# A graph-attention and graph-convolution kernel: third group of each block divided, end of the first stage reordered

**Profile.** One profiled execution on the slowest core, in us unless ns is written; L12 is line 12 of the kernel. 1 busy time (PEld: TensorE's weight loads), 2 busy tenths in 40 slices (PEclk: granted clock), 3 DMA queues, 4 the chain that ended last, 5 costly groups with the idle time before them and its releaser, 6 DMA issues. The chain is left out here.

```text
span 6333.6 us, 103877 instructions
## 1 busy us (share of the span) xinstructions
PE 4779.4 (75%) x19579; PEld 2479.1 (39%) x19579; DVE 2971.8 (47%) x8393; ACT 1536.1 (24%) x5110; POOL 4552.1 (72%) x4760
## 2 busy tenths in 40 slices
PE   7577777777777777888788887886777777777776
PEld 6333333333333353444444444443333333333333
DVE  5666666666666663333333333333444444444443
ACT  3222222222222241111111111111222222222222
POOL 2577777777777747777777777776777777777775
PEclk9788888888888858888888888887888888888888
DMA  7444444444444464444444444443444444444443
GB/s 217 125 131 133 131 132 132 132 132 133 130 133 132 130 194 123 124 125 123 125 123 125 124 125 125 125 125 103 130 132 130 130 131 130 130 132 131 130 132 106
DMA packets 470937, 832.58 MB, mean 131 GB/s; under 512 B 158357, under 2 KB 298082, under 8 KB 470882
## 3 DMA queue, kind: packets, MB, share of 16 engines
q0 software_dynamic: 226480, 627.90, 34.9%
q1 hardware_dynamic: 199984, 165.11, 8.9%
q10 hardware_dynamic: 44418, 38.94, 2.0%
HBM read 773.37 MB, written 58.13 MB: 131 GB/s over the span
## 5 line engine op out<-in xcount | busy, mean ns | idle before, releaser
L734 POOL DMA_INDIRECT work<-table,idx x4689 | 4459.3, 951 | 1598.1 <-issue 1300.0
L1107 PE MATMUL wide<-work,hots 128*64 128x256 f32 (+1 forms) x9378 | 2934.4, 467 | 787.2 <-DMA work<-table,idx 568.4
L1107 PEld LDWEIGHTS wide<-work,hots 128*64 128x64 f32 x9378 | 1434.0, 165 | 2010.8 <-issue 1482.1
L1733 DVE TENSOR_TENSOR sums<-sums,wide 128x128 f32 x782 | 225.7, 289 | 2040.1 <-PE wide L1123 1909.5
L840 ACT ACTIVATE group_sums<-wide 64x256 f32<-64x256 f32 (+1 forms) x1173 | 445.3, 380 | 1928.6 <-PE wide L1112 1917.5
L1112 PE MATMUL wide<-heads 64*64 64x256 f32 (+1 forms) x2346 | 871.4, 456 | 0.0
L1720 DVE TENSOR_SCALAR hots<-wide,rel_cols,heads 128x64 f32<-128x64 f32 x3126 | 812.2, 338 | 102.3 <-DVE sums L1733 99.7
L1123 PE MATMUL wide<-ident,group_sums 64*128 64x64 f32 x2346 | 383.1, 243 | 131.6 <-ACT group_sums L840 107.7
L1112 PEld LDWEIGHTS wide<-heads 64*64 64x64 f32 x2346 | 246.2, 147 | 578.1 <-issue 578.1
L1549 DVE TENSOR_TENSOR work<-work,wide 128x1024 f32<-128x1024 f32 x391 | 465.6, 1219 | 9.4 <-ACT wide L866 1.3
L1123 PEld LDWEIGHTS wide<-ident,group_sums 64*128 64x128 f32 x2346 | 231.4, 137 | 430.0 <-issue 414.8
(11 more groups left out here) (209 smaller groups left out, 2941.7 us busy)
## 6 DMA issues: line engine op xcount, KB each, us to landing
heads<-table SPq DMA_DIRECT2D x1173, 64.0 KB
work<-table,idx POOLq DMA_INDIRECT x4689
heads<-rel_flat SPq DMA_DIRECT2D x130, 192.0 KB, 3.3
table<-work SPq DMA_DIRECT2D x48, 264.0 KB, 2.1
table<-heads ACTq DMA_DIRECT2D x129, 96.0 KB
heads<-table SPq DMA_DIRECT2D x129, 96.0 KB, 2.5
out<-heads ACTq DMA_DIRECT2D x129, 96.0 KB
work<-in_x SPq DMA_DIRECT2D x48, 256.0 KB, 3.0
```

Source lines behind the costliest of these rows:

```text
L734: pool.indirect_dma_start(gathered(blk.slot, widths[r])[0:blk.rows, c, 0:row_widths[r]], None, tables[r], bass.IndirectOffsetOnAxis(ap=idx ...
L1107: mm = pe.matmul(banks[2 + half][0:WINDOW, 0:widths[r]], hot[blk.slot][0:rows, c * WINDOW:(c + 1) * WINDOW], gathered(blk.slot, widths[r]) ...
L1733: dve.tensor_tensor(win, win, new, ALU.add).then_inc(R[r]["added"], 1)
```

**Old kernel.**

- time, median of 3 runs: 6334.61 us (6331.67 to 6338.67)
- profiled execution, its own time: 6335.45 us
- its span: 6333.6 us
- granted TensorE clock, mean over the span: 0.829
- TensorE matmul busy: 4779.4 us (75%)
- VectorE busy: 2971.8 us (47%)
- ScalarE busy: 1536.1 us (24%)
- GpSimd busy: 4552.1 us (72%)
- GpSimd, gathers of all stages (line 734): 4459.3 us in 4689 of them, 951 ns each; 1598.1 us idle just before them

**Reference program.**

```python
# layer 0: attention
h = einsum('ni,hio->hno', x, W)
attn_src, attn_dst = (h * a_src).sum(-1), (h * a_dst).sum(-1)
e = leaky_relu(attn_src[:, src] + attn_dst[:, dst], 0.2)
e = exp(e - max(e))
p = e / (segment_sum(e.T, dst, N)[dst].T + 1e-10)
out = segment_sum(p * h[:, src], dst, N) + x
x = layernorm(x + out)
# layer 1: two convolutions, gcn(x, W, b) = segment_sum(w * (x @ W)[src], dst, N) + b
g = gcn(x, W1, b1)
y = leaky(gcn(leaky(concat(g, x[root])), W2, b2))
out = leaky(concat(y, g[root]) @ Wl + bl)
x = layernorm(x + out)
```

**Change tried.**

- Third group: the first two chunks of a block's third group are summed at the end of the block's own step; the other two chunks and the self edges stay where they were, in the next block's step after the matmul of the maximum.
- x has six buffers in place of four.
- The window bases that are taken from the destinations are spread over the partitions by a store to DRAM and a load back, in place of 13 matmuls of one row ahead of batch 42.
- The source and destination rows are turned to columns in quads of four between the last batches (39 to 42 and 46 to 49), into two banks, in place of after the last batch. The two weights' rows are turned right after the last batch, ahead of the turned maxima, and copied by ScalarE in place of VectorE.
- Of the region that has to be zero before the attention stage, all but the two weight stages is cleared before the weights' store has landed.

Semaphores that the change renames or merges are left out of the diff.

```diff
         pair_of_batches(TURNS - 1, stages)
 
     T0, T1 = 2, 4
-    X0, ROWS0, ROWS1 = 4, 3, 5
-    BASE_AT = 41
+    X0, ROWS0, ROWS1 = 6, 3, 5
+    IDX_AT, REL_AT = 39, 46
     PARTS0 = [(0, 28), (28, 44), (44, FULL_TILES // T0 + 2)]
...
         base_raw = take(GROUPS).bitcast(I32)
         base_f = take(ROWT * P // GROUP)
         self_from, self_to = take(GROUPS), take(GROUPS)
-        base_wide = take(ROWT * P)
+        base_wide, base_cols = take(ROWT * P), take(ROWT)
 
         take = carve(work)
         w0 = take(KB * XW).rearrange("p (k f) -> p k f", k=KB)
...
             sp.dma_start(rel_flat.rearrange("(p f) -> p f", p=P), rel16).then_inc(w_saved, 16)
             store_part(len(PARTS0) - 1)
 
-            sp.wait_ge(cols_done, COLS2)
+            sp.wait_ge(stage_done, 2 * QUADS)
             sp.dma_start(w_cols, w_stage).then_inc(w_saved, 16)
             sp.dma_start(fv_cols, fv_stage).then_inc(w_saved, 16)
             sp.wait_ge(w_saved, 48)
...
                 pool.memset(rows[P - 32:P, :], 0.0).then_inc(heads_zero, 1)
             pool.wait_ge(heads_zero, HEADS_ZERO - 1)
             pool.memset(heads[:, STAGED:N], 0.0).then_inc(heads_zero, 1)
+            pool.wait_ge(base_done, 3)
+            pool.dma_start(base_flat.rearrange("(o f) -> o f", o=1), base_wide[0:1, :]).then_inc(base_in, 16)
             pool.wait_ge(w_scattered, 16 * 2)
             scatter(1, w_scattered, *weights)
+            pool.wait_ge(base_in, 16)
+            pool.dma_start(base_cols, base_flat.rearrange("(p k) -> p k", k=ROWT)).then_inc(base_in, 16)
             pool.wait_ge(w_scattered, 16 * 4)
             pool.wait_ge(heads_zero, 4)
             load_rows(w_rows_in, (flat_w, w_rows), (flat_fv, fv_rows))
...
             act.wait_ge(consts_ok, N_CONSTS)
             act.wait_ge(cols_done, QUADS)
             first_idx(0)
+            act.wait_ge(rows_f, 3)
+            for j, stage in enumerate((w_stage, fv_stage)):
+                for quad in range(QUADS):
+                    n = min(4, ROWT - 4 * quad)
+                    act.wait_ge(cols_turned, (2 + j) * QUADS + quad + 1)
+                    act.activation(stage.rearrange("p (c k) -> p k c", k=ROWT)[:, 4 * quad:4 * quad + n, :],
+                                   banks[quad % 4][:, 0:n * P].rearrange("p (k e) -> p k e", e=P), ACT.Copy).then_inc(stage_done, 1)
             act.wait_ge(packing, CHECKED)
             act.wait_ge(scattered, 16 * 4)
             act.wait_ge(w_scattered, 16 * 4)
             act.activation(sums[:, 0:4 * RW], zero_win[:, 0:1].broadcast_to((P, 4 * RW)), ACT.Copy).then_inc(sums_zero, 1)
-            act.wait_ge(cols_done, COLS1)
 
             def write_iota():
-                act.wait_ge(cols_done, COLS2)
+                act.wait_ge(stage_done, 2 * QUADS)
                 act.activation(iota_p, iota_f[:, :], ACT.Copy).then_inc(iota_ok, 1)
 
             def copy_group(r, blk, q):
...
                 mm.then_inc(p0_mm, 1)
             for bt in FIRST[0:2]:
                 turn_x(bt)
-            pe.wait_ge(w0_ok, 1)
-
-            def turn_cols(nth, rows):
-
-                for quad in range(QUADS):
-                    at_least(pe, cols_done, nth * QUADS + quad - 3)
-                    for i, k in enumerate(range(4 * quad, min(4 * quad + 4, ROWT))):
-                        mm = pe.transpose(banks[quad % 4][:, i * P:(i + 1) * P], rows[:, k * P:(k + 1) * P], ident[:, :])
-                    mm.then_inc(cols_turned, 1)
+            pe.wait_ge(w0_step, 2 * KB + 2)
+
+            def turn_quad(rows, quad, bank):
+
+                for i, k in enumerate(range(4 * quad, min(4 * quad + 4, ROWT))):
+                    mm = pe.transpose(banks[bank][:, i * P:(i + 1) * P], rows[:, k * P:(k + 1) * P], ident[:, :])
+                mm.then_inc(cols_turned, 1)
 
             for bt in FIRST:
                 mm_x(bt)
                 if bt.b + 2 < len(FIRST):
                     turn_x(FIRST[bt.b + 2])
-                if bt.b == BASE_AT:
-
-                    pe.wait_ge(consts_ok, N_CONSTS)
-                    pe.wait_ge(base_done, 3)
-                    for k in range(ROWT):
-                        mm = pe.matmul(banks[7][:, k:k + 1], base_wide[0:1, :].rearrange("o (p k) -> o k p", k=ROWT)[:, k, :],
-                                       ones[0:1, 0:1], start=True, stop=True)
-                    mm.then_inc(base_mm, 1)
+                for nth, rows, at in ((0, src_f, IDX_AT), (1, dst_f, REL_AT)):
+                    quad = bt.b - at
+                    if 0 <= quad < QUADS:
+                        pe.wait_ge(rows_f, nth + 1)
+                        at_least(pe, cols_done, nth * QUADS + quad - 1)
+                        turn_quad(rows, quad, 6 + quad % 2)
 
             pe.wait_ge(p0_row, len(FIRST))
-            pe.wait_ge(rows_f, 1)
-            turn_cols(0, src_f)
-            pe.wait_ge(base_done, 6)
+            pe.wait_ge(base_done, 7)
             for j, row in enumerate((self_from, self_to)):
                 pe.matmul(banks[4 + j][:, 0:GROUPS], ones[0:1, :], row[0:1, :], start=True, stop=True).then_inc(base_mm, 1)
-            pe.wait_ge(rows_f, 2)
-            turn_cols(1, dst_f)
-
+            pe.wait_ge(w_rows_in, 16 * 4)
+            for j, rows in enumerate((w_rows, fv_rows)):
+                for quad in range(QUADS):
+                    at_least(pe, stage_done, (j - 1) * QUADS + quad + 1)
+                    turn_quad(rows, quad, quad % 4)
+            pe.wait_ge(cols_done, 2 * QUADS)
             pe.wait_ge(span_step, 7)
             for j in (0, 1):
                 pe.transpose(banks[6][0:1, j * P:(j + 1) * P], worst[:, j:j + 1], ident[:, :]).then_inc(span_turned, 1)
-            pe.wait_ge(w_rows_in, 16 * 4)
-            turn_cols(2, w_rows)
-            turn_cols(3, fv_rows)
-            pe.wait_ge(cols_done, COLS2)
+            pe.wait_ge(stage_done, 2 * QUADS)
 
             def pick(blk, q):
 
...
                     pe.wait_ge(adst_group, blk.group + q + 1)
                     pe.sem_inc(adst_done, 1)
 
-            def sum_group(r, blk, q):
+            def sum_chunks(r, blk, q, chunks):
 
                 half, rows = (blk.slot + q) % 2, blk.rows
-                at_least(pe, R[r]["group_copied"], blk.group + q - 1)
-                for c in range(q * GROUP, q * GROUP + blk.sizes[q]):
+                for c in chunks:
                     mm = pe.matmul(banks[2 + half][0:WINDOW, 0:widths[r]], hot[blk.slot][0:rows, c * WINDOW:(c + 1) * WINDOW],
                                    gathered(blk.slot, widths[r])[0:rows, c, :], start=(c == q * GROUP), stop=False)
+
+            def sum_head(r, blk, q):
+
+                at_least(pe, R[r]["group_copied"], blk.group + q - 1)
+                sum_chunks(r, blk, q, range(q * GROUP, q * GROUP + EARLY_CHUNKS))
+
+            def sum_tail(r, blk, q):
+
+                half, rows = (blk.slot + q) % 2, blk.rows
+                sum_chunks(r, blk, q, range(q * GROUP + EARLY_CHUNKS, q * GROUP + blk.sizes[q]))
                 if r == 0 and q == 0:
                     pe.wait_ge(self_scaled, blk.b + 1)
                     pe.sem_inc(waited, 1)
                 mm = pe.matmul(banks[2 + half][0:WINDOW, 0:widths[r]], hot_self[blk.slot][:, q * WINDOW:(q + 1) * WINDOW],
                                self_rows(blk.slot, widths[r])[:, q, :], start=False, stop=True)
                 mm.then_inc(R[r]["group_done"], 1)
+
+            def sum_group(r, blk, q):
+
+                sum_head(r, blk, q)
+                sum_tail(r, blk, q)
 
             def turn_group(r, blk, q):
 
...
                     pe.sem_inc(waited, 1)
                     pe.matmul(max_col, minus_ones[0:1, :], run_max[s][0:1, 0:1], start=True, stop=True).then_inc(max_wide, 1)
                 if last:
-                    q = len(last.sizes) - 1
-                    pe.wait_ge(scaled, last.group + q + 1)
-                    sum_group(0, last, q)
+                    sum_tail(0, last, len(last.sizes) - 1)
                 ahead = len(nxt.sizes) if nxt else 0
                 if blk:
                     pe.wait_ge(R[0]["hot_ready"], blk.b + 1)
                 sum_scaled(1)
                 for q in range(len(blk.sizes) - 2 if blk else 0):
                     turn_group(0, blk, q)
+                if blk:
+                    q = len(blk.sizes) - 1
+                    pe.wait_ge(scaled, blk.group + q + 1)
+                    sum_head(0, blk, q)
 
             def attend_windows():
                 first = full_block(0, 0)
...
                 dve.wait_ge(p0_split, at + 5)
                 dve.tensor_tensor(piece[2], left, piece[1], ALU.subtract).then_inc(p0_split, 1)
 
-            split_part(0)
-
             dve.wait_ge(packing, W_PACKED)
             dve.memset(base_f[0:1, :], 0.0).then_inc(base_done, 1)
             dve.wait_ge(rows_in, 16 * 6)
             dve.wait_ge(base_done, 1)
```

(71 more changed lines are left out.)

**Effect.** The kernel now needs 1.1% less time.

The changed kernel takes 6262.35 us (6260.71 to 6263.29) against 6334.4 us; the ratio is 0.9885, 95% interval 0.9868 to 0.9903. So it is faster by 72 us. The forecast direction was right; the gain is a third more than the 55 us of the sum, and the time lies at the lower end of the range, 6262 us.

A forecast was written before the change was run, and what follows sets the result against it. GpSimd's gathers, one every 1.25 us, were taken to set the pace. 28 us from the first stage and long wait plus 27 us in attention gave 55 us, so 6280 us, range 6262 to 6306.

The forecast's parts named there:

- the 55 us of the sum: Whole kernel: predicted gain, 28 us from the first stage and long wait plus 27 us from attention; later stages unchanged.
- The long wait (25.4 us): GpSimd's wait when the 24 gathers filling both slots are issued before the first block is summed; claimed to go.
- the base matmuls and their slow clock: First stage: base matmuls and the slow clock they leave were claimed to stretch one ScalarE gap to 9.92 us.
- the small waits: Attention stage: GpSimd waiting for TensorE to free a slot, 58.3 us in 95 waits, about 30 us beyond the usual.
- the term of 27 us: Attention stage: gain counted from dividing the third group, which frees its slot last, out of about 30 us.
- 1.9 us of matmuls: Attention: half of the third group's eight matmuls (3.79 us) move to where TensorE idled 2.22 us before the maximum.
- The strongest way to the other side: Attention: early half delays the maximum's transpose every block, costing 249 us less 28, about 6555 us; chance of slower 0.03.

**Why the forecast had the right direction and too small a gain.**

The main cause of the outcome: GpSimd's gathers, one every 1.25 us, set the pace of the attention stage, and the change takes away its waits for sums that came late. The 73.9 us of the span are 32.0 us at the stage's beginning, 40.9 us along its 131 blocks (37.2 in small late starts, 3.7 in gathers that took less time), and 1.0 us elsewhere. The sum of 55 us was short by 18: by 4 at the beginning and by 14 along the blocks: 10 of late starts, 7.8 of which the profile did not put down to TensorE, so that they were left out of the sum, and 3.7 of the gathers' own time. That is the step that failed most.

**That GpSimd's waits are what can be won: right.** Its gathers took 4459.3 us busy before and 4453.6 after; the idle time in front of them fell by 76 us.

**The long wait (25.4 us) goes, and 3 us with it, 28 us in all: right in mechanism, short by 4.** The first block's scores were put at 193 us and came at 190.3, after 221.7 before. The wait shrank to 1.8 us, and the first gather started 8.4 us earlier, not 3. With the weights turned last again, and still copied by ScalarE, the scores came at 204.1, with the whole clear late again at 200.5 (some 2.5 us of each are an earlier difference of the traces): the way of the weights and the clear were both real terms. But the forecast moved the weights' copies to ScalarE, and what counted was the order of the turns: with the weights last the first loads came 14.1 us after the verdict on the windows, as before the change (14.4), against 2.1 in the changed kernel.

**That the base matmuls and their slow clock were what the batches lost: wrong, and this is the step that failed in the first stage, although its total came out near.** The forecast gave six x buffers no worth. The last batch's copy started 13.0 us earlier, but the 9.92 us stall of the base matmuls was only exchanged for one of 8.61 us, where TensorE waits for the subtraction of the bases and then multiplies at the slower clock (3.83 us for 2.00, at a granted clock of 0.50). With four buffers put back the last copy started at 171.8 in place of 156.3 us and the first gather at 183.6 in place of 168.2. With four buffers, the old order of the weights and the old clear, the 25th gather started at 239.5 us, as with the old first stage (231.8 in the kernel before, 238.5 with only the third group divided): by themselves the bases by DRAM and the columns between the batches brought nothing that shows. Whether six buffers alone would have brought as much in the kernel before is open.

**That the third group frees its slot last and its division ends the small waits: right; the term of 27 us was mis-sized, it measured 40.9.** The forecast took only the waits that the profile puts down to TensorE, 58.3 us in 95 less 0.30 each, 30 us, and called 27 of it gain. Every late start (over 0.32 us idle before a gather) was at the first gather of a third group, also the 26 with 7.8 us that the profile put down to "issue" and not to TensorE: 38.3 us in all, of which 1.1 were left. With the change but the third group whole the stretch from the 25th gather to the last took 1980.2 us, as before (1978.9); with the division alone 1939.1, as after (1938.0). The remaining 3.7 us are gathers that took longer than the usual 0.95 us; why they became fewer is open.

**That 1.9 us of matmuls, half of a third group's, move ahead: right in size.** From the end of the maximum's matmul to the end of the third group it took 4.47 us in the mean of 129 blocks before and 2.38 in the mean of 128 after, 2.1 us less. The clock made single blocks differ: in the mean it took 1.7 us where the four matmuls left behind the maximum (the late half) ran at full clock, and 3.0 where they ran at half clock. The Trainium skill says in TensorE: Matmul & The Clock Gate, Part 1: The HAM clock gate, that the throttled state is the default and that activity releases it. The trace agrees where the early half stood right ahead of the maximum's transpose: in all 21 such blocks the late half ran at full clock, 0.28 us a matmul. In the other 107 it did so in 37, ran at half clock in 52 and in between in 18. Over the whole stage the granted clock was 0.83 before and 0.80 after, so a share of the clock in the gain is not shown.

**The strongest way to the other side, priced at 249 us, that the early half in TensorE's queue delays every maximum: it happens in one block of six, and costs nothing that shows.** In 21 of 128 blocks the transpose of the maximum came over 0.1 us after its operand was ready, up to 1.89 us, behind the early half; before, it came 0.06 us after it. But in these blocks the third group still ended earlier than before, and the late starts left in the stage are 1.1 us in all. The rival priced the delay as if the path of the maximum set the pace in every block; the pace is GpSimd's.

The Trainium skill, Perfetto Trace Analysis, Optimization Strategy, advises to look for gaps of the most contended engine and for the semaphore behind them, and reads the same gap repeated as a possible lack of room for the next tile. The trace agrees: in the changed kernel with the third group summed whole again, gaps of 0.7 us over the usual came back every 30.7 us, one turn of the two slots.

**What to carry to other kernels.**

Count late starts of the pacing engine by their place in the loop, whatever releaser the profile names; a place that is always the same can name the buffer that comes free too late. A stage that starts with a filled pipeline can be gated by its first sum, as here, so trace what stands between the last producer and the first consumer, and undo each piece on its own: here buffers, the order of two turns and a clear carried it, and the rewritten bases and columns, left without these three, did not. Read a clock over all turns of a loop and not from one: a block in which the moved matmuls seemed to raise the clock for the rest stood beside as many at half clock, and the stage's mean clock fell from 0.83 to 0.80.

**What the runs showed that was not expected.**

- Sums of the same shape took 0.47 us a matmul at a granted clock of 0.50 to 0.54 and 0.28 us at 1.00. In the same place of the loop, right after the maximum's matmul, the four of a third group that stayed there ran at full clock in 58 of 128 blocks, at half clock in 52, and in between in 18.
- A clear of 10432 columns started 2.12 us after VectorE's instruction before it, one of 3328 columns 0.64 us after, in otherwise the same place. The cause is open.
- The same instructions in the attention stage took 1933.8 to 1941.5 us between the same two gathers in six kernels with the divided group; the sum of gathers' time over the usual 0.95 us was 9.7 to 13.9 us in them.
